# First norm of the tower: the reciprocal deviation by a full-width product, a logarithm and an exponential

**Trace summary.** How to read it: one execution, slowest core, us unless ns; L and a number is a source line. 1 busy time by engine, 2 the same in 40 slices (tenths; PEclk the granted TensorE clock), 3 DMA queues, 4 the chain that set the end, 5 groups by cost and what they waited for, 6 DMA issues and landing times. The chain is left out here.

```text
span 1123.0 us, 27431 instructions
## 1 busy us (share of the span) xinstructions
PE 882.7 (79%) x9913; PEld 705.4 (63%) x9913; DVE 707.3 (63%) x2106; ACT 436.8 (39%) x1066; POOL 519.8 (46%) x754
## 2 busy tenths in 40 slices
PE   5899999999999999999999999731112887778700
PEld 4677887778787887887887887520112665556500
DVE  4367777777777777777777776526776544333236
ACT  0144545545545545545445455410000433222217
POOL 3434444444444445445445443000001588888757
PEclk8599999999999999999999999955555999898955
DMA  6000010010011011001000000037000144333365
GB/s 227 1 2 12 12 54 20 9 51 26 9 49 28 9 40 38 9 23 54 8 12 12 9 12 11 9 85 254 0 0 7 36 73 65 61 61 59 36 182 232
DMA packets 55664, 53.21 MB, mean 47 GB/s; under 512 B 18815, under 2 KB 50496, under 8 KB 55288
## 3 DMA queue, kind: packets, MB, share of 16 engines
q1 hardware_dynamic: 44280, 43.17, 12.7%
q0 software_dynamic: 11264, 8.40, 5.7%
HBM read 35.58 MB, written 21.50 MB: 51 GB/s over the span
## 5 line engine op out<-in xcount | busy, mean ns | idle before, releaser
L497 ACT ACTIVATE pT<-ring 85x680 f32<-85x680 f32 x256 | 187.5, 732 | 315.7 <-PE ring L358 315.6
L614 DVE TENSOR_REDUCE mp<-ring 85x4 f32<-85x676 f32 x256 | 218.8, 855 | 38.0 <-PE ring L353 32.6
L353 PE MATMUL ring<-ks,qs 32*85 32x170 f32 x2048 | 211.6, 323 | 11.1 <-DVE mp L614 4.1
L358 PE MATMUL ring<-qs,ks 32*85 32x170 f32 x2048 | 211.0, 322 | 1.4 <-ACT pT L497 0.8
L353 PEld LDWEIGHTS ring<-ks,qs 32*85 32x85 f32 x2048 | 135.3, 149 | 69.8 <-DVE mp L614 35.8
L281 POOL TENSOR_TENSOR gx<-xz,tokpack 128x169 f32<-128x169 f32 x320 | 162.8, 534 | 7.1 <-DMA tokpack<-in_tokpack 7.1
L358 PEld LDWEIGHTS ring<-qs,ks 32*85 32x85 f32 x2048 | 134.9, 149 | 3.1 <-ACT pT L497 1.7
L950 POOL DMA_INDIRECT xg<-h_rows,idx x64 | 64.4, 1006 | 141.8 <-issue 133.8
L377 PE MATMUL bank<-gx,tokpack 128*128 128x170 f32 x640 | 119.1, 318 | 0.3 <-issue 0.3
L970 POOL DMA_INDIRECT acc_rows<-yw,sidx x64 | 102.1, 1595 | 23.0 <-issue 17.7
L293 POOL TENSOR_TENSOR rs<-ve,mhalf 85x2 f32<-85x2 f32 x64 | 44.3, 692 | 143.4 <-DVE ve L631 143.4
(11 more groups left out here) (194 smaller groups left out, 1666.5 us busy)
## 6 DMA issues: line engine op xcount, KB each, us to landing
xz<-in_xz SPq DMA_DIRECT2D x64, 182.5 KB, 3.8
acc_rows<-h_rows SPq DMA_DIRECT2D x1, 5408.0 KB, 21.3
w<-in_W SPq DMA_DIRECT2D x16, 256.0 KB, 3.5
fin<-acc_rows SPq DMA_DIRECT2D x4, 896.0 KB, 9.7
out_tokens<-fin SPq DMA_DIRECT2D x4, 896.0 KB, 3.5
h_rows<-h SPq DMA_DIRECT2D x64, 42.5 KB
h_rows<-h SPq DMA_DIRECT2D x64, 42.0 KB
tokpack<-in_tokpack SPq DMA_DIRECT2D x1, 1165.0 KB, 7.7
```

What stands on the lines that cost most here:

```text
L353: plain = mm(ring[0:HT, u, t * TP:t * TP + TP], qs[rows, (r + 3) % 4, G, half(t)], ks[rows, (r + 3) % 4, G, :], start=True, stop=True)
L358: turned = mm(ring[0:HT, 2 + u, t * TP:t * TP + TP], ks[rows, (r + 2) % 4, G, half(t)], qs[rows, (r + 2) % 4, G, :], start=True, stop=True)
L497: activation(pT[:, r % 2, G, h:h + 2].rearrange("p h t c -> p h (t c)"), ring[0:HT, 2:4, 0:2 * TP], ACT.Exp).then_inc(s_e, 1)
L614: V.tensor_reduce(mp[:, :, G, at:at + 33:32].rearrange("p t h -> p h t"), ring[0:HT, 0:2, 0:2 * TP].rearrange("p h (t c) -> p h t c", t=2) ...
```

**Starting point.**

| what | before |
|---|---|
| time, median of 3 runs | 1122.74 us (1120.83 to 1123.12) |
| the profiled execution: time, span | 1125.08 us, 1123.0 us |
| busy in the span: TensorE, VectorE, ScalarE, GpSimd | 882.7, 707.3, 436.8, 519.8 us |
| busy in 300 to 600 us: TensorE, VectorE, ScalarE, GpSimd | 297.3, 225.9, 152.7, 142.4 us |
| one step of the pipeline without statistics (start of L674 to its next start) | 10.50 us |
| one 170-column ScalarE activation with a bias (L519) | 0.40 us |
| GpSimd in the first norm of one image: power L298, diagonal L300 | 0.73, 0.47 us |

**Task.**

```python
def _layernorm(x, g, b):
    mu = jnp.mean(x, axis=-1, keepdims=True)
    var = jnp.mean((x - mu) ** 2, axis=-1, keepdims=True)
    return (x - mu) * jax.lax.rsqrt(var + LN_EPS) * g + b
...
x = _layernorm(features, ln_g, ln_b)
q_s = (x @ wq + bq).reshape(b, l, h, d).transpose(0, 2, 1, 3)
k_s = (x @ wk + bk).reshape(b, l, h, d).transpose(0, 2, 1, 3)
```

**Patch.** The squares are summed over all channels by one product with a full matrix of 1/128, which gives every row the variance; ScalarE takes the logarithm (with epsilon as bias) and the exponential of -1/2 times it. The diagonal matrix, the product with ones, GpSimd's power for the first norm and VectorE's addition of epsilon go. The product for the token statistics moves to another bank and to behind the first two convolution products; in a step with statistics VectorE's work on them and the pixel sums come after the query update, and `inmr` is computed in the next step.

```diff
@@ gpsimd
             if tok:
                 pool.wait_ge(s_y, i + 6)
+                edge(pool, q, s_vp, i + 5)
                 G.tensor_tensor(sq[:], yT[:, (r + 5) % UN, :], yT[:, (r + 5) % UN, :], ALU.mult).then_inc(s_sy, 1)
...
-            if tok:
-                pool.wait_ge(s_vz, i + 6)
-                G.tensor_tensor(rs[:], ve[:], mhalf[0:HT, 0:2], ALU.pow).then_inc(s_rs, 1)
-                pool.wait_ge(s_rs, i + 6)
-                G.tensor_tensor(diag[:], ident[0:HT, 0:HT].unsqueeze(1).to_broadcast([HT, 2, HT]),
-                                rs[:].unsqueeze(2).to_broadcast([HT, 2, HT]), ALU.mult).then_inc(s_dg, 1)
@@ tensor
             if att:
-                w(pe, s_xT, p + 1)
                 pe.wait_ge(s_e, 4 * a + 4)
                 edge(pe, q, s_va, a + 1)
                 edge(pe, q, s_ou, a)
-                edge(pe, q, s_vz, p + 1)
+                edge(pe, q, s_R, p + 1)
...
-            if tok or devs:
+            if tok:
                 w(pe, s_ou, a + 1)
-                edge(pe, q, s_xT, c)
-                edge(pe, q, s_st, min((i + 6) // 4 + 1, NI // 4) if isinstance(q, int) else 0)
-            if devs:
-                pe.wait_ge(s_pt, i + 11)
-                ins = mm(b5[:, 8:16], npix[:], part[:].rearrange("p a b -> p (a b)"), start=True, stop=True)
-                if not tok:
-                    ins.then_inc(s_vp, 1)
-            if tok:
+                w(pe, s_R, c)
                 pe.wait_ge(s_sy, c + 1)
-                for t in range(2):
-                    ins = mm(b5[0:HT, t:t + 1], sq[:, half(t)], mean[:, 0:1], start=True, stop=True)
-                ins.then_inc(s_vp, 1)
+                mm(b5[:, 0:TP], mean[:], sq[:], start=True, stop=True).then_inc(s_vp, 1)
...
                 convolution(range(0, 2))
+            if score or devs:
+                w(pe, s_qs, p + 1)
+                w(pe, s_q2, b)
+            if devs:
+                w(pe, s_st, 2 * (q + 1) + r // 4)
+                pe.wait_ge(s_pt, i + 11)
+                mm(b7[:, 2 * TP:2 * TP + 8], npix[:], part[:].rearrange("p a b -> p (a b)"), start=True,
+                   stop=True).then_inc(s_sp, 1)
             if score:
-                w(pe, s_qs, p + 1)
                 pe.wait_ge(s_m, 4 * b + 4)
-                edge(pe, q, s_q2, b)
...
-            if tok:
-                pe.wait_ge(s_dg, c + 1)
-                mm(b5[:, 0:TP], ones[:], diag[:].rearrange("p t c -> p (t c)"), start=True, stop=True).then_inc(s_R, 1)
@@ scalar
+        nc.scalar.preload_act_table_set("natural_log_exp_and_others")
...
                 activation(ks[:, (r + 4) % 4].rearrange("p g c -> p (g c)"), b6[:, 0:2 * TP], ACT.Copy).then_inc(s_ks, 1)
+            if tok:
+                act.wait_ge(s_vp, c + 1)
+                activation(lnv[:], b5[:, 0:TP], ACT.Ln, bias=eps[:]).then_inc(s_ln, 1)
+                act.wait_ge(s_ln, c + 1)
+                w(act, s_xT, c)
+                activation(rstd[:], lnv[:], ACT.Exp, scale=-0.5).then_inc(s_R, 1)
             if exps:
                 exponentials(3)
@@ vector
+            if r % 4 == 2 and conv:
+                was = 2 * (q + 1) + (r - 1) // 4
+                dve.wait_ge(s_is, was + 1)
+                V.scalar_tensor_tensor(inmr[:, r // 4, :], stat[:, :, 0], -1.0, istd[:, r // 4, :], ALU.mult,
+                                       ALU.mult).then_inc(s_nm, 1)
+                dve.wait_ge(s_nm, was + 1)
             if conv:
...
                 maxima(2)
-            if tok or devs:
-                dve.wait_ge(s_vp, i + 8 if isinstance(i, int) and i < -5 else i + 7)
-            if devs:
-                V.tensor_copy(stat[:].rearrange("p a b -> p (a b)"), b5[:, 8:16]).then_inc(s_st, 1)
-            if tok:
-                edge(dve, q, s_rs, c)
-                V.tensor_scalar(ve[:], b5[0:HT, 0:2], LN_EPS, None, ALU.add).then_inc(s_vz, 1)
-            if devs:
-                dve.wait_ge(s_st, k + 1)
-                V.tensor_tensor(ivar[:], stat[:, :, 0], stat[:, :, 0], ALU.mult).then_inc(s_iv, 1)
-                dve.wait_ge(s_iv, 2 * k + 1)
-                V.scalar_tensor_tensor(ivar[:], stat[:, :, 1], TOK_EPS, ivar[:], ALU.add, ALU.subtract).then_inc(s_iv, 1)
-            if sums:
+            if sums and not devs:
                 dve.wait_ge(s_pt, i + 11)
                 pixel_sums(i + 11, r + 11, 16 * (q + (r + 11) // UN + 1))
...
                 V.tensor_tensor(queries, queries, b7[:, 0:2 * TP], ALU.add).then_inc(s_q2, 1)
+            if devs:
+                dve.wait_ge(s_sp, k + 1)
+                V.tensor_copy(stat[:].rearrange("p a b -> p (a b)"), b7[:, 2 * TP:2 * TP + 8]).then_inc(s_st, 1)
+                dve.wait_ge(s_st, k + 1)
+                V.tensor_tensor(ivar[:], stat[:, :, 0], stat[:, :, 0], ALU.mult).then_inc(s_iv, 1)
+                dve.wait_ge(s_iv, 2 * k + 1)
+                V.scalar_tensor_tensor(ivar[:], stat[:, :, 1], TOK_EPS, ivar[:], ALU.add, ALU.subtract).then_inc(s_iv, 1)
             if tok:
                 dve.wait_ge(s_R, c + 1)
-                V.tensor_tensor(xT[:, (r + 5) % 2, :], b5[:, 0:TP], yT[:, (r + 5) % UN, :], ALU.mult).then_inc(s_xT, 1)
+                V.tensor_tensor(xT[:, (r + 5) % 2, :], rstd[:], yT[:, (r + 5) % UN, :], ALU.mult).then_inc(s_xT, 1)
+            if sums and devs:
+                dve.wait_ge(s_pt, i + 11)
+                pixel_sums(i + 11, r + 11, 16 * (q + (r + 11) // UN + 1))
             if conv:
                 dve.wait_ge(s_cv, y + 1)
                 dve.wait_ge(s_tb, y + 1)
                 V.scalar_tensor_tensor(yT[:, (r + 6) % UN, 0:TOK], b4[:, 0:TOK], istd[:, group, at:at + 1], tb[:], ALU.mult,
                                        ALU.add).then_inc(s_y, 1)
-            if devs:
-                dve.wait_ge(s_is, k + 1)
-                V.scalar_tensor_tensor(inmr[:, r // 4, :], stat[:, :, 0], -1.0, istd[:, r // 4, :], ALU.mult,
-                                       ALU.mult).then_inc(s_nm, 1)
-                dve.wait_ge(s_nm, k + 1)
```

More of the change, by code:

```diff
@@ L77, in tower_tokens @@
     mean = sb("mean", [KP, KP])
-    ones = sb("ones", [HT, KP])
     lng, lnb, bv = (col[:, i:i + 1] for i in range(2, 5))
@@ L109, in tower_tokens @@
     sq = sb("sq", [KP, TP])
-    ve = sb("ve", [HT, 2])
-    rs = sb("rs", [HT, 2])
+    eps = sb("eps", [KP, 1])
+    lnv = sb("lnv", [KP, TP])
+    rstd = sb("rstd", [KP, TP])
     ss = sb("ss", [HT, 2])
@@ L115, in tower_tokens @@
     rs2 = sb("rs2", [HT, 2])
-    diag = sb("diag", [HT, 2, HT])
     xT = sb("xT", [KP, 2, TP])
@@ L152, in tower_tokens @@
     s_vp = sem("s_var_psum")
-    s_vz = sem("s_var")
-    s_rs = sem("s_rstd")
+    s_ln = sem("s_log_var")
+    s_sp = sem("s_sums_psum")
     s_vz2 = sem("s_sum_var")
     s_rs2 = sem("s_sum_rstd")
-    s_dg = sem("s_diag")
-    s_R = sem("s_rstd_spread")
+    s_R = sem("s_rstd")
     s_xT = sem("s_xT")
@@ L258, in _ @@
         fills = ((gx[:, :, :, TOK:TP], 0.0), (yT[:, :, TOK:TP], 0.0), (mp[:], 0.0), (va[:, :, :, :, DH:32], 1.0),
-                 (mhalf[:], -0.5), (mean[:], 1.0 / E), (npix[:], 1.0 / NPIX), (ones[:], 1.0))
+                 (mhalf[:], -0.5), (mean[:], 1.0 / E), (npix[:], 1.0 / NPIX), (eps[:], LN_EPS))
         assert len(fills) == FILLS
```

**After the run.** Faster: a run takes 1.6% less time than it did.

The changed kernel takes 1105.21 us (median of four runs, 1099.62 to 1106.69) against 1122.93 us before; the ratio is 0.9839, 95% interval 0.9814 to 0.9864. That is 17.7 us faster, twice the forecast of 8.6 us. The time lies 0.2 us inside the fast end of the forecast's range (1105 to 1122 us); the forecast itself was missed by 9 us. One disturbed run of the kernel before (1184.35 us) counts in its median but not in the ratio; without it the median is 1122.74 us.

What follows compares the result with a forecast made beforehand. TensorE was taken to set the tower's pace (busy 297 of 300 us). 48 x -0.29 + 15 x 0.35 = -13.9 + 5.3 = -8.6 us gave 1114 us, range 1105 to 1122, with 0.82 for faster by over 0.2%.

Steps and rivals of the forecast that it cites:

- the spread product: TensorE's product that spreads the diagonal, before the next convolution product in each tower step; removing it saves 0.33 us.
- the two variance products: Two one-column products on TensorE become one 170-column product at 0.36 us, worth about the same; nothing comes off.
- 0.04 us is lost elsewhere: TensorE's part before the last score phase, level with VectorE, whose maximum ends that phase's wait; 0.04 us put as loss.
- an ordinary image: Tower step without token statistics: predicted to gain 0.29 us, counted 48 times.
- an image with statistics: Every fourth image: yT delayed about 1.25 us, TensorE idles about 0.8 us; net loss 0.35 us, counted 15 times.
- the statistics product: TensorE's product for the token statistics in every fourth image, priced at 0.25 us on top of the idle time.
- logarithm and exponential: On ScalarE, where it idles: about 0.8 us added, both functions expected under one table, so no reload.
- GpSimd's power and diagonal: GpSimd's 0.73 and 0.47 us leave a chain that TensorE did not wait for.
- 48 + 15 steps: The sum over tower images: 48 x -0.29 + 15 x 0.35 = -8.6 us.
- The strongest way to the slower side: Delayed yT also pushes back next image's squares and first maximum: 1.5 us lost per statistics image, +8.6 us, 1131 us.

**Why the prediction was right in the steady part and wrong in the total.**

The forecast was 1114 us, 8.6 us less; measured were 1105.2 us, 17.7 us less (ratio 0.9839, interval 0.9814 to 0.9864). The main cause of the outcome is twofold. TensorE sets the pace of the steps and loses one product in each. A product put back in its place cost 13.5 us over 61 steps, so that is what the missing one is worth; the changed kernel pays 4.9 us of it for the delayed yT and the rest of its new order, and 8.6 us remain. The rest of the outcome came in the fill of the pipeline, which the forecast did not price: from the first square to the first query update it went from 31.3 to 17.9 us in the profiled runs. Of these 22 us the end of the tower took back 4; the two profiled executions ended 19.2 us apart, the medians are 17.7 us apart.

The steps of the forecast, one by one:

- Forecast: the spread product is worth 0.33 us to TensorE, the two variance products are a wash, 0.04 us is lost elsewhere, so an ordinary image gains 0.29 us. It gained 0.26 us (10.50 to 10.24). With the product put back it was 10.53 us.
- Forecast: an image with statistics loses 0.35 us, since VectorE's statistics and pixel sums now delay yT and TensorE idles 0.8 us, with 0.25 us more for the statistics product. TensorE idled 0.7 us (seven waits, 4.9 us), and the step with the statistics product was 0.11 us longer than an ordinary one (10.35 for 10.24). Four steps together went from 42.36 to 41.89 us, 0.47 us less; the forecast had 3 x 0.29 - 0.35 = 0.52 us.
- Forecast: logarithm and exponential add about 0.8 us to ScalarE where it idles, under one table. They take 0.40 and 0.35 us, and the trace shows no table load in the steps. The Trainium skill, page "ScalarE: Activation LUTs", section "Table sets: the hidden batching unit", has one set that holds both functions; the trace agrees: one load of 1.28 us at ScalarE's start, and no other before the stage of the experts.
- Forecast: GpSimd's power and diagonal leave a chain that TensorE did not wait for, and the sum is the steps alone. **This is the step that failed.** The chain is hidden where eight images are in work at once, but not in the fill: there TensorE waited 1.72 us for the first diagonal. The sum had terms for 48 + 15 steps and put the fill at nothing without a reason, though the slices of the page of before showed the clock at 5 tenths in the second slice. The fill gave 13.4 us in the profiled runs.
- The strongest way to the slower side, a loss of 1.5 us in each image with statistics, did not come: with three ordinary gains of 0.26 us and 0.47 us in all, such an image lost 0.31 us.

What the fill is made of was found by holding the clock with additional products. In the kernel before at full clock the fill took 21.7 us in place of 31.3: 9.6 us were half clock in the profiled run, and the kernel took 1114.7 us against 1121.1 us, so 6.4 us at the median (4.8 us by the ratio of all runs, with an interval from 2.0 to 7.7). With ScalarE's table load moved to its start as well, the fill took 20.5 us: 1.3 us for the load. The changed kernel with its clock held took 16.3 us there: 4.2 us for the shorter chain, of which 3.0 us are the first image's way from the squares to xT and the rest was not isolated. The changed kernel itself, 17.9 us, gives 1.7 us back to a clock that is at half from 22 to 32 us. Together: -9.6 - 1.3 - 4.2 + 1.7 = -13.4 us.

So in the profiled fill most of the gain, 7.9 of 13.4 us, is clock: the changed kernel's TensorE got its full clock at 32 us and kept it, where the kernel before lost it at 39.2 us and had it back at about 59.7 us. Its size is partly a draw: the kernel before takes 1113 to 1125 us from run to run, and its faster runs have the higher mean granted clock (of 25 runs, the 11 up to 1118.54 us have 0.882 to 0.892, the 14 above 0.878 to 0.884).

Why the clock came back sooner in the changed kernel was not isolated. The waits of TensorE fit, each seen in one profile: behind the table load in the kernel before it idled 1.9 us for the squares, and the clock fell; with a second load put into the changed kernel's fill it idled 1.15 us, the clock fell for 3.4 us, and the fill was 3.4 us longer in all; without that load it idled 0.36 us, and the clock stayed. But the load is not all of it. With the load moved to the start and the old chain kept, the clock was at half from 20 to 43 us.

What the change is worth without table load and clock is best seen with the clock of the fill held in both and the load at the start in both. The kernels so treated took 1112.98 and 1101.90 us, 11.1 us apart; 4.2 us of chain and 8.1 us of pace (644.41 to 636.34 us) make 12.3 us. The profiles of the two agree: the lead is 12.7 us at the last query update (711.27 against 698.57 us) and 11.6 us at the first load of the next stage (735.40 against 723.83 us), so about 1 us goes at the end of the tower. The profiled run of the changed kernel itself also lost 4 us of its lead at the end of the tower, 3 of them in one step at half clock (12.86 us for 9.82). With a second table load the same step took 9.87 us, so this too varies; what decides it was not isolated.

The Trainium skill, page "TensorE: Matmul & The Clock Gate", section "Part 1: The HAM clock gate (the "warmup" mystery)", says that the clock is throttled by default and that activity releases it, and that the number of slow products varies from run to run. The runs here agree with the variation: the 25 runs of the kernel before spread over 12.4 us, and their granted clock goes with their time. The same section puts the cost of the slow start below 1% of a typical kernel's span. This agrees too, 6.4 us at the median being 0.6% of 1121 us; but that is about a third of what the change gained.

**What to carry to other kernels.**

Price the fill and the drain of a pipeline apart from its steady steps: an operation that hides behind eight images in the steady part stands bare in the fill, and here waits of TensorE there were followed by half clock for what came next. Before summing steps, look at the granted clock of the first and last slices. Where an engine works in a fixed order, moving an operation to another engine saves also the queue in front of it: here 3 us of latency for two operations of 1.15 us in all.

**What the runs showed of the hardware.**

- TensorE can be busy and stay at 1.2 GHz for long. The windows of the kernel before, columns as above, have it busy all the time from 50 to 59 us at half clock; the full clock came at about 59.7 us. The busy rows hide this, since the slow clock makes each product longer.

```profile
50.00:59.00 9.00, 9.00 (x43) 7.29 (x43) 2.91 (x10) 1.84 (x5) 2.15 (x3) 0.50 0.00 0
59.00:60.00 1.00, 1.00 (x6) 1.00 (x6) 0.78 (x2) 0.00 (x0) 0.00 (x0) 0.65 0.00 0
```

- The full clock was lost after idle times of TensorE shorter than 2 us: it fell at 39.2 us after TensorE's idle time of 1.93 us in the kernel before, and at 36.4 us after one of 1.15 us with a second table load in the changed kernel.
- A table load of 1.28 us in the path cost 1.27 us at full clock; in the fill where the clock dipped behind it, the fill was 3.4 us longer.
- Products whose result nobody reads, put into waits of TensorE, held the full clock and made the kernel before 6.4 us faster at the median (4.8 us by the ratio of all runs).
